# Normalized tiles moved ahead of the second rotary unit, and row maxima negated on GpSimd

**Trace summary.** The page is one execution under the profiler, slowest core; times in us unless marked ns, Lnnn a source line. Parts: engine busy times, 40 slices in busy tenths (PEclk is TensorE's granted clock), DMA queues, the critical chain, the costliest instruction groups (busy, mean ns, idle before and its releaser), DMA issues.

```text
span 919.1 us, 13284 instructions
## 1 busy us (share of the span) xinstructions
PE 835.3 (91%) x4876; PEld 588.9 (64%) x4876; DVE 548.5 (60%) x901; ACT 447.4 (49%) x587; POOL 330.5 (36%) x344
## 2 busy tenths in 40 slices
PE   0799898999989899988899889997989999999997
PEld 0588787877778687633433343432768888888885
DVE  5877888877346676867988888990461111112232
ACT  6867777776516132325777777878221111111110
POOL 5787888879910354610432342222010000000000
PEclk9899999999999999967999999999899999999999
DMA  7433444335247021303110111000202222234555
GB/s 187 145 114 138 161 160 158 139 144 206 111 176 242 12 80 47 104 13 94 37 33 5 36 36 33 6 1 2 93 0 92 92 92 92 91 98 152 204 188 183
DMA packets 38539, 91.86 MB, mean 100 GB/s; under 512 B 12478, under 2 KB 21438, under 8 KB 31308
## 3 DMA queue, kind: packets, MB, share of 16 engines
q1 hardware_dynamic: 38460, 91.01, 29.1%
q10 hardware_dynamic: 16, 0.01, 0.0%
HBM read 62.29 MB, written 28.45 MB: 99 GB/s over the span
## 4 chain that ended last, share of the span: by engine, by line
PE 60%; DVE 19%; ACT 7%; issue 6%; POOL 5%; DMA 1%; SPq 0%; DVEq 0%; POOLq 0%; ACTq 0%
DVE maxima L1184 8%; PE ps L1350 7%; PE ps L1351 7%; PE ps L1352 7%; PE ps L1574 6%; PE ps L1501 5%; PE ps L1368 4%; PE ps L1370 4%; PE ps L1369 4%; PE ps L1559 2%; ACT lines L850 2%; DVE ps L1055 2%; DVE ps L1051 2%; POOL w_scaled L698 2%; PE ps L1584 1%
## 5 line engine op out<-in xcount | busy, mean ns | idle before, releaser
L1184 DVE TENSOR_REDUCE maxima<-ps 128x1 f32<-128x512 f32 (+3 forms) x320 | 184.3, 630 | 29.8 <-PE ps L1507 19.6
L982 ACT ACTIVATE probs<-ps,qk_unscale 128x1024 f32<-128x1024 f32 (+1 forms) x192 | 164.2, 899 | 72.6 <-PE ps L1559 70.9
L1350 PE MATMUL ps<-xT_hi,wT 128*128 128x512 f32 x448 | 180.6, 403 | 11.7 <-DVE wT L1063 5.8
L1351 PE MATMUL ps<-xT_hi,wT 128*128 128x512 f32 x448 | 177.7, 397 | 0.0
L1352 PE MATMUL ps<-xT_lo,wT 128*128 128x512 f32 x448 | 177.6, 396 | 0.0
L1071 DVE TENSOR_TENSOR hid<-silu_g,ps 128x512 f32<-128x512 f32 (+1 forms) x56 | 38.3, 685 | 137.9 <-PE ps L1352 137.1
L806 POOL TENSOR_SCALAR_AFFINE_SELECT probs<-probs 128x256 f32<-128x256 f32 x128 | 51.5, 407 | 184.6 <-ACT probs L982 184.5
L1501 PE MATMUL ps<-stack_k,stack_q 48*128 48x512 f16 (+3 forms) x384 | 109.0, 350 | 7.1 <-DVE maxima L1184 4.8
L1350 PEld LDWEIGHTS ps<-xT_hi,wT 128*128 128x128 f32 x448 | 86.2, 192 | 32.4 <-DVE wT L1063 8.6
L864 ACT ACTIVATE silu_g<-ps 128x512 f32<-128x512 f32 x56 | 33.2, 592 | 136.2 <-PE ps L1352 136.1
L1352 PEld LDWEIGHTS ps<-xT_lo,wT 128*128 128x128 f32 x448 | 86.1, 192 | 18.7
(11 more groups left out here) (131 smaller groups left out, 1360.0 us busy)
## 6 DMA issues: line engine op xcount, KB each, us to landing
wT<-weights_split SPq DMA_DIRECT2D x35, 1024.0 KB, 4.7
weights_split<-wT SPq DMA_DIRECT2D x21, 1024.0 KB, 3.9
codes<-in_L_ffn_gate_q SPq DMA_DIRECT2D x14, 256.0 KB, 3.3
codes<-in_L_ffn_up_q SPq DMA_DIRECT2D x14, 256.0 KB, 3.8
codes<-in_L_ffn_down_q SPq DMA_DIRECT2D x14, 256.0 KB, 3.1
raw_w<-in_L_attn_qkv_w SPq DMA_DIRECT2D x4, 768.0 KB, 6.2
stack_q<-qk_rows SPq DMA_DIRECT2D x42, 64.0 KB
stack_k<-qk_rows SPq DMA_DIRECT2D x42, 64.0 KB
```

Of the source, the lines that this page charges most:

```text
L982: act.activation(probs[step % 3][pair][:, :, c:HALF], ps[:, 2 * pair:2 * pair + 2, c:HALF], ACT.Exp, scale=qk_unscale[:, 1:2]).then_inc(ex ...
L1184: dve.tensor_reduce(maxima[:, c // BANK, st, heads[0]:heads[-1] + 1:2], ps[:, side_bank(item), 0:len(heads) * width].rearrange("p (j n) -> ...
L1350: pe.matmul(bank, w[0], xT_hi[:, kt, cols], start=kt == 0, stop=False)
L1351: pe.matmul(bank, w[1], xT_hi[:, kt, cols], start=False, stop=False)
```

**Timings so far.**

- median of 3 runs: 918.69 us
- profiled execution, its own time: 920.82 us
- span of its trace: 919.1 us
- mean granted TensorE clock: 0.957
- busy: PE, PEld, DVE, ACT, POOL: 91%, 64%, 60%, 49%, 36%
- start of the first projection matmul of the QKV stage: 306.01 us
- attention, group 0's first scores: 394.89 us
- maxima on VectorE (line 1184): 320 instructions, mean 630 ns, 8% of the chain that ended last

**Computes.**

```python
def block(x):                                   # x: 1 x 1024 x 512, f32
    x = x + 0.5 * ffn(layernorm(x))             # NF4 weights, 512 -> 1792 -> 512, silu(g) * u
    x = x + attn(layernorm(x))
    return x + 0.5 * ffn(layernorm(x))

def attn(h):                                    # 32 heads of 16
    q, k, v = split(h @ qkv_w + qkv_b)
    q, k = rope(q), rope(k)                     # x * cos + swapped(x) * sin
    scores = q @ k.T / sqrt(16)                 # causal mask, 1024 x 1024 per head
    probs = softmax(scores)                     # needs each row's maximum
    return (probs @ v) @ out_w + out_b
```

**Change tried.** Five things change. VectorE normalizes the first two tiles of the second half behind the sine product of unit 0 instead of unit 1. The negation and the split of the maxima move from VectorE (two instructions) to GpSimd (three, over a new f32 tile), with the turn of the first half's maxima placed after 6 tiles of the second half and not after 3. GpSimd fills the padding of the V tile behind unit 4 and not behind the last one. The PSUM banks of the later QKV items are rotated by three. The first scores wait only for the last users of their own banks; the wait for all of V and its padding moves to the first product with V.

```diff
@@ -140,6 +140,7 @@
 
 
         max_rows = [at(f"max_rows{half}", (178, 176)[half], [2 * GH, HALF], F16) for half in range(2)]
+        neg_scaled = at("neg_scaled", 179, [P, 2, HT, GH], F32)
         out_bias = at("out_bias", 162, [P, E], F32)
         stack_q = [at(f"stack_q{n}", kib, [P, 2, S], F16) for n, kib in enumerate((0, 16, 28))]
         stack_k = [at(f"stack_k{n}", kib, [P, 2, S], F16) for n, kib in enumerate((8, 116, 36))]
@@ -395,7 +396,7 @@
                 while k < len(work) and (sum(cost[:k]) * sum(columns) < sum(cost) * sum(columns[:n + 1])):
                     side.append(work[k])
                     k += 1
-                    if k == NMAX_LOW + 3:
+                    if k == NMAX_LOW + 6:
                         side.append(("max_rows", g + 1, 0))
                 if n == (0 if g > 0 else HT - 1):
                     side.insert(1, ("max_rows", g, 1))
@@ -435,7 +436,7 @@
         def qkv_slot(item):
 
             k = [other for other in QKV_PLAN if other[0] in ("qk", "v")].index(item)
-            return k, 2 + k % 6 if k < QKV_LOW else (k - QKV_LOW) % 5
+            return k, 2 + k % 6 if k < QKV_LOW else (k - QKV_LOW + 3) % 5
 
         def wait_apart(eng, signal, count):
 
@@ -789,13 +790,35 @@
                 pool.tensor_tensor(qk_lo[i % 3][:, :], turned[i % 3][:, :], qk_hi[i % 3][:, :], ALU.subtract
                                    ).then_inc(qk_lo_ready, 1)
 
+            def negate_max(g, half):
+
+                k = 2 * g + half
+                if half == 0:
+                    pool.wait_ge(side_taken["dve"], side_count(("max", g, NMAX_LOW - 1)))
+                    top_of_row = maxima[:, 0, 0:HT, :]
+                else:
+                    pool.wait_ge(row_max_step, g + 1)
+                    top_of_row = row_max[:, :, :]
+                if g > 0:
+                    pool.wait_ge(side_taken["act"], side_count(("max_rows", g - 1, half)))
+                pool.tensor_scalar(neg_scaled[:, half, :, :], top_of_row, -1.0 / ROW_UNIT, 0.0, ALU.mult, ALU.add
+                                   ).then_inc(neg_max_ready, 1)
+                pool.wait_ge(neg_max_ready, 3 * k + 1)
+                pool.tensor_copy(neg_max[:, half, :, :, 0], neg_scaled[:, half, :, :]).then_inc(neg_max_ready, 1)
+                pool.wait_ge(neg_max_ready, 3 * k + 2)
+                pool.tensor_tensor(neg_max[:, half, :, :, 1], neg_scaled[:, half, :, :], neg_max[:, half, :, :, 0], ALU.subtract
+                                   ).then_inc(neg_max_ready, 1)
+
             by_cosine(0)
             for i in range(1, QK_UNITS):
                 by_cosine(i)
+                if i == QK_UNITS - 1:
+                    negate_max(0, 0)
                 rope_lo(i - 1)
+                if i == HT:
+                    pool.memset(v_ext[:, :, :, D:D + 1], 1.0).then_inc(v_padded, 1)
+                    pool.memset(v_ext[:, :, :, D + 1:32], 0.0).then_inc(v_padded, 1)
             rope_lo(QK_UNITS - 1)
-            pool.memset(v_ext[:, :, :, D:D + 1], 1.0).then_inc(v_padded, 1)
-            pool.memset(v_ext[:, :, :, D + 1:32], 0.0).then_inc(v_padded, 1)
 
             for kind, g, *rest in ATTEND:
                 if kind == "score" and DIAG[rest[0]]:
@@ -805,6 +828,8 @@
                     wait_apart(pool, exp_done, 2 * NPV * g + 2 * n + pair + 1)
                     pool.affine_select(out=tile, in_=tile, compare_op=ALU.is_ge, fill=0.0, base=0,
                                        pattern=[[0, 2], [1, P]], channel_multiplier=-1).then_inc(diag_masked, 1)
+                if kind == "max" and (g, rest[0]) != (0, NMAX_LOW - 1) and rest[0] in (NMAX_LOW - 1, NMAX - 1):
+                    negate_max(g, int(rest[0] == NMAX - 1))
                 if kind == "score" and 1 <= g <= KT and rest == [HT + 1, 1]:
                     c = g - 1
                     pool.wait_ge(out_bias_loaded, 16)
@@ -1181,30 +1206,19 @@
                 item = ("max", g, n)
                 st, c, width, heads = MAX_TILES[n]
                 dve.wait_ge(side_ready, SIDE_AT[item] + 1)
+                if n == 0 and g > 0:
+                    dve.wait_ge(neg_max_ready, 6 * g - 5)
+                if n == NMAX_LOW and g > 0:
+                    dve.wait_ge(row_max_step, g)
                 dve.tensor_reduce(maxima[:, c // BANK, st, heads[0]:heads[-1] + 1:2],
                                   ps[:, side_bank(item), 0:len(heads) * width].rearrange("p (j n) -> p j n", n=width),
                                   AX.X, ALU.max).then_inc(side_taken["dve"], 1)
-                if n in (NMAX_LOW - 1, NMAX - 1):
-                    negate_max(g, int(n == NMAX - 1), side_count(item))
-
-            def negate_max(g, half, taken):
-
-                k = 2 * g + half
-                dve.wait_ge(side_taken["dve"], taken)
-                if half == 0:
-                    top_of_row = maxima[:, 0, 0:HT, :]
-                else:
-                    top_of_row = row_max[:, :, :]
+                if n == NMAX - 1:
+                    dve.wait_ge(side_taken["dve"], side_count(item))
+                    if g > 0:
+                        dve.wait_ge(neg_max_ready, 6 * g - 2)
                     dve.tensor_tensor(row_max[:, :, :], maxima[:, 0, HT:ST, :], maxima[:, 1, HT:ST, :], ALU.max
                                       ).then_inc(row_max_step, 1)
-                    dve.wait_ge(row_max_step, g + 1)
-                if g > 0:
-                    dve.wait_ge(side_taken["act"], side_count(("max_rows", g - 1, half)))
-                dve.tensor_scalar(neg_max[:, half, :, :, 0], top_of_row, -1.0 / ROW_UNIT, None, ALU.mult
-                                  ).then_inc(neg_max_ready, 1)
-                dve.wait_ge(neg_max_ready, 2 * k + 1)
-                dve.scalar_tensor_tensor(neg_max[:, half, :, :, 1], top_of_row, -1.0 / ROW_UNIT, neg_max[:, half, :, :, 0],
-                                         ALU.mult, ALU.subtract).then_inc(neg_max_ready, 1)
 
             dve.wait_ge(squares_summed, 1)
             dve.tensor_reduce(norm_squared[:, 0:1], ps[:, 2, 0:KT + 1], AX.X, ALU.add).then_inc(norm_taken, 1)
@@ -1230,7 +1244,7 @@
                     by_sine(i)
                     if i == QK_UNITS - 1:
                         rope_sum(i)
-                    if i == 1:
+                    if i == 0:
                         dve.wait_ge(rstd_ready, 4)
                         normalize(HT)
                         normalize(HT + 1)
@@ -1512,7 +1526,7 @@
             def turn_max_rows(g, half):
 
                 item = ("max_rows", g, half)
-                pe.wait_ge(neg_max_ready, 2 * (2 * g + half) + 2)
+                pe.wait_ge(neg_max_ready, 3 * (2 * g + half) + 3)
                 wait_side_bank(item)
                 for t in range(HT):
                     ins = pe.matmul(ps[0:2 * GH, side_bank(item), t * P:(t + 1) * P],
@@ -1550,10 +1564,11 @@
                         pe.wait_ge(max_rows_in[half], 64 * (g + 1))
                     if e >= 2:
                         pe.wait_ge(exp_done, e - 1)
-                    elif pair == 0:
-                        pe.wait_ge(qk_biased, QK_UNITS)
-                        pe.wait_ge(v_taken, ST)
-                        pe.wait_ge(v_padded, 2)
+                    else:
+                        for bank in (2 * pair, 2 * pair + 1):
+                            last, n_last = [other for other in QKV_PLAN if other[0] in ("qk", "v")
+                                            and qkv_slot(other)[1] == bank][-1]
+                            pe.wait_ge(qk_biased if last == "qk" else v_taken, n_last + 1)
                     for j in range(2):
                         rows = slice(j * SLOT, j * SLOT + KB)
                         ins = pe.matmul(ps[:, 2 * pair + j, c:HALF], stack_k[g % 3][rows, pair, kt * P:(kt + 1) * P],
@@ -1565,7 +1580,10 @@
                     half, kt = PV_STEPS[n]
                     c = first_col(half, kt)
                     step = NPV * g + n
-                    if kt == 0 and 2 * g + half > 0:
+                    if step == 0:
+                        pe.wait_ge(v_taken, ST)
+                        pe.wait_ge(v_padded, 2)
+                    elif kt == 0:
                         pe.wait_ge(ctxT_taken, 2 * g + half)
                     if DIAG[n]:
                         pe.wait_ge(diag_masked, 2 * NDIAG * g + 2 * sum(DIAG[:n + 1]))
```

**Outcome.** New time over old: 0.9894, so faster.

The changed kernel takes 909.96 us (median of 7 runs, 905.43 to 912.96) against 919.14 us before (7 runs, 917.35 to 920.44); the ratio is 0.9894, 95% interval 0.9876 to 0.9913. That is 9.2 us less, inside the range. The profiled execution took 912.72 us, span 911.0 us: it is one of the slower runs of the changed kernel. The mean granted clock was 0.962 in it and 0.975 in the 905.43 us run. The profiled execution of the kernel before, 920.82 us, was slower than each of its seven timed runs. So the traces show where time went, and the timed runs how much.

The account below looks back on a forecast made before the run. In attention VectorE and TensorE were taken to share the bound, busy 26.60 and 27.00 us of a group's 29.70 us. The terms, -4 - 0.5 - 6.3 + 1, made -9.8 us; forecast 908.5 us, range 901.5 to 914.5.

Parts of the forecast that it names:

- 6.3 us from the negation: Attention: the first half's negation leaves VectorE's chain; 1.2 us saved in four groups with the long form, 0.5 in three.
- the later answer of GpSimd: Attention: second half's maxima turn some 0.4 us later; three more tiles cover the first half alone; 1 us lost, seven groups.
- the 2 us a group that could have made the kernel slower: Attention: GpSimd, behind its masks, answers late, TensorE stands, clock stays low; seven groups, 923 us; chance of slower 0.03.
- 4 us from the earlier normalized tiles: QKV stage start: transposes 3.5 us sooner, about 3 us less half clock; VectorE's rotary work leaves 4 of 6.5 us.
- 0.5 us from the banks: End of QKV stage: rotated banks let the first scores start before the last V tile is taken, saving 0.5 us.

**Why the prediction was right, and where its terms were off.**

The prediction was 908.5 us (its sum, 9.8 us off 918.69 us, makes 908.9) and the kernel took 909.96 us. The direction held, and the two places in which time was gained. But that the sum came out is in part luck: its terms were off in opposite directions, and the largest gain has another cause than the one it was priced by.

**Main cause.** Most of the time was gained in attention, and there not from what VectorE no longer does, but from a collision that ended. In four of the eight groups GpSimd starts 512-wide additions just as VectorE negates the first half's maxima. VectorE's second negating instruction then takes 1.20 us where it takes 0.18 us in other groups; TensorE, out of free side banks, stands 1.49 us, and in three of the four groups the clock falls for a while. With one added wait, which lets GpSimd begin that work only behind the exponentials of a later step, and both instructions left on VectorE, six attention periods fell from 176.4 to 168.3 us, which is 8.1 of the 9.5 us that they fell by in the changed kernel, and the kernel took 913.12 us against 918.28 us. With the negation moved to GpSimd, and tiles, padding, banks and first waits as they were, the periods made 167.0 us and the kernel took 912.31 us.

The Trainium skill, "SBUF — State Buffer", section "Who interferes with whom", says that a VectorE instruction with two inputs in SBUF contends with a GpSimd instruction that reads SBUF, and that whichever comes second waits until the first is through. The trace agrees: the negating instruction has two such inputs, started 0.10 us behind the addition and ended with it.

**Step: 6.3 us from the negation, 1.2 us in each of four groups and 0.5 us in each of three others, less 1 us because GpSimd answers later.** As a whole it was sized well: with the negation alone moved the kernel took 6.0 us less (ratio 0.9930, 0.9906 to 0.9955), where 5.3 us had been forecast. Its parts were not. The 1.2 us were right where the clock had not fallen: that period went from 29.05 to 27.82 us. Missing was the half clock behind the stand: the three other periods were 30.43 us, 1.4 us longer, and fell to 27.82 us too. The size for groups without the collision was too large: 28.03 to 27.82 us is 0.2 us; TensorE has 26.0 us of work in 28.0 us there. Net -9.5 us in six periods of these traces, where 5.3 us had been forecast in seven. The term was mis-sized because the long instruction was priced by its own length, as load that leaves VectorE, and the clock that its hold costs was left out. Not all of the 9.5 us reaches the kernel's time, as half clock came up elsewhere: in the trace with the negation alone moved, the stretch from the first scores to the copy in group 1 took 52.48 us and not 49.33 us, at a granted clock of 0.67 and not 0.72.

**Step: the later answer of GpSimd costs 1 us, covered for the first half by three more tiles.** Right in kind: at the turn of the second half's maxima TensorE stands 0.36 us for GpSimd, where it showed no such wait before. It did not grow to the 2 us a group that could have made the kernel slower. For the first half, a period is 28.16 us with the turn back at 3 tiles and 27.83 us at 6 tiles. The extra distance works with GpSimd alone: given to the kernel before, it made it slower (922.48 us against 918.28 us).

**Step: 4 us from the earlier normalized tiles, most of 6.5 us of stand and half clock, and 0.5 us from the banks.** Too large. With the earlier tiles, the padding, the banks and the first waits alone the kernel took 916.20 us against 918.28 us, ratio 0.9978 (0.9963 to 0.9993): 2.1 us, about half of the 4.5 us; what the banks add was not measured apart. The transposes started at 315.27 us and not at 314.7 (the prediction's 36 matmuls at 0.24 us end at 314.65 us, not at 314.4; before they ended at 314.46 us). The stand was not saved but spread: TensorE stood 1.18, 2.17 and 0.60 us for normalized tiles, 4.0 us in all, where it had stood 3.75 us once. What was saved is the half clock behind the stand, as foreseen: the granted clock was 1.00 in the 9.7 us behind the three projection units, where it had been 0.65. The ninth projected unit reached VectorE's shuffle 2.2 us sooner (43.02 us behind the first projection matmul, before 45.21). The timed runs agree: among those with a mean granted clock of 0.966, the kernel before took 915.42 and 915.61 us and the one with this part alone 914.59 to 915.96 us. A single trace does not size this stage, as its half clock differs from execution to execution: with the negation alone moved, the first scores came 85.30 us behind the first projection matmul in one trace and 88.25 us in another, whose program is the same up to there (changed kernel 86.65 us; before 88.88).

**What was not in the sum.** In the trace after, the last attention group took 26.33 us and not 23.04 us, with a granted clock of 0.81 and not 1.00. With the negation alone moved it took 23.06 us; in the traces with the earlier tiles alone and with the one added wait it took 24.91 and 24.43 us. Where half clock falls differs from run to run, and the runs of the changed kernel spread over 7.5 us, those of before over 3.1 us (5.3 us in 22 further runs). This 3.3 us is why 2.2 us less to the first scores and 9.5 us less in the six periods give a trace that is only 8.1 us shorter. What decides whether the clock falls there stays open.

**What to carry to other kernels.**

When a tiny instruction shows two durations (0.18 and 1.20 us here), find what the other engine runs beside the long ones before moving it away: one wait that shifts the wide work gave 5.2 of the 9.2 us. Price a hold of VectorE by what TensorE does behind it, and look at the granted clock of the periods with and without the stand. And when a late result is moved forward, add up all stands behind it: here the first transposes came 2.9 us sooner, and TensorE still stood 4.0 us in place of 3.75 us, for the tiles behind.

**What the runs showed of the hardware that was not expected.**

An instruction of 16 elements in a partition can cost a period 2.4 us: 1.0 us of hold, and 1.4 us of half clock (30.43, 29.05 and 28.03 us). VectorE's one-tensor instruction suffers too: the first negating instruction, which reads one tensor, took 0.40 us next to a causal mask on GpSimd and 0.18 us elsewhere, and two normalizations took 2.89 us next to cosine products, where one that began with GpSimd idle took 0.53 us. The Trainium skill, "SBUF — State Buffer", the same section, names `tensor_scalar` among the operations that can take both port pairs and then contend with GpSimd; these durations agree with that.
